# A transformer layer on one core: the layer norm spread over the slots of a group, its second half on GpSimd, and weights split more sparsely, most of them in the first feed-forward step

## The chip, the core and the metric

The kernel runs on one core of a Trainium2 chip. The core has five engines with queues of their own: TensorE (PE; its weight loads are shown as PEld), VectorE (DVE), ScalarE (ACT), GpSimd (POOL) and SyncE (SP, which here only issues transfers). They meet only at semaphores: an instruction waits until a count is reached, and all that stands behind it in the same queue waits too. The metric is the device time of one execution in microseconds (us); lower is better.

## The reference

One decoder layer on 32 sequences of 128 rows, 512 wide, 16 heads of 32, in float32:

```python
ln_out = layernorm(hidden_states, ln1_s, ln1_b)
qkv = ln_out @ w_qkv + b_qkv
...
ctx = merge_heads(attention(split_heads(q), split_heads(k), split_heads(v), ltor_mask))
x = hidden_states + (ctx @ w_ao + b_ao)
ln_out = layernorm(x, ln2_s, ln2_b)          # q from x, k and v from encoder_states
...
x = x + cross_out
ln_out = layernorm(x, ln3_s, ln3_b)
mlp_out = gelu(ln_out @ w1 + b1) @ w2 + b2
return x + mlp_out
```

with `layernorm(x) = (x - mean) * rsqrt(var + 1e-5) * scale + bias`, scores times 1/sqrt(32) and mask, and a softmax over 128 columns.

## The kernel before, in words

**Precision.** Each float32 operand of a projection is scaled and split into a high and a low float16 part, and each product is three passes (low x high, high x low, high x high). Splitting a 128 x 512 piece of a weight takes an ACT operation (high part, L842) and a DVE operation (low part, L1073), after a transfer of the piece into one of two staging buffers (`pass_piece`). A further visit of each piece, the look, finds the largest magnitude for the scale (L1061, L1065, L1069).

**Order of the work.** A group `g` is two sequences. Groups 0 to 15 are self-attention, 16 to 31 cross-attention; they form one software pipeline, written out by hand for each engine as `slot(g, n, cur, prev, nxt)` with eight slots `n` a group (slot = one sequence and four heads). Within a group slots 0 to 3 are sequence 0, 4 to 7 sequence 1. PE does in one slot the projections of the next group, the scores of this one, the transposes of the probabilities of two slots ago (L536, `transpose_probs`), the products with V and the output projection of the group before. The middle groups of each half are hardware loops (`Looped`), the others written out. Then the feed-forward part: eight steps of four sequences, 16 substeps `j` each, with its own queues; PE does `up(j)` and then `down(j - 2)`.

**A softmax's way through the engines.** DVE scales the scores (L855) and masks them with a running minimum (L865, four with their read-outs), ACT does the exponentials (L743), DVE the reciprocal of the sums (L874, `invert_sums`, two slots later), GpSimd the division (L1214, `normalise`), PE the transposes (L536), ACT the copy (L734). In each slot DVE's reciprocal of two slots ago stands behind what its queue holds of the slot before.

**The norm.** Group `g` works out the norm of group `g + 2`: `statistics` (L907) and `moments` (L911) on DVE, `root` on GpSimd (L1195, L1198), `centre` (L922: (x - mean) * scale) and `norm` (L931: times 1/deviation, plus bias) on DVE. Before the change all of it stands in slots 5, 6 and 7. The result is flipped by PE (L632) and split (L773, L889) for the next group's projections; a cross-attention group has the first of these flips in its slot 0.

**Other work of GpSimd.** Besides division and root it prepares the mask (L1207, L1209) and adds the bias row to the residual (L1222); that sum waits in `output_row` (L882) on DVE.

**Weights.** Self-attention's are split at the start, after `look_self` (L1018) and the spreading of the maxima through PE (`SPREAD_AT`). Cross-attention's 16 pieces are split in groups 12 and 13, the feed-forward part's 32 pieces in groups 27 to 30, one piece a slot (`visit`, `split_weights`). Groups 10 and 26 work out their scales, groups 14 and 30 load the new norm rows and scale them (`input_scales`).

## Time and profile before

| | us |
|---|---|
| median of 3 runs | 1839.23 (1834.67 to 1840.08) |
| profiled execution, its own time | 1837.03 |
| span of its profile | 1835.2 |
| busy: PE / DVE / ACT / POOL | 1708.2 / 1087.7 / 1040.2 / 532.2 |
| from the first scores (53.0) to the feed-forward part (1151.1) | 1098.1 |
| feed-forward part | 684.1 |

Busy time is a share of the whole span over stages that differ: in the feed-forward part PE has next to no gap, in the attention part it is one of four engines that wait for each other, and at the start it waits for weights. So the whole-span shares say little, and the stretches below are what to read. The granted clock of PE is 1.00 at 2.4 GHz and 0.50 at 1.2 GHz; a stretch's number is the mean.

### The profile page before, as it was taken

How to read it: one execution, taken by the hardware profiler on the slowest of the kernel's cores; microseconds unless marked ns; L12 is line 12 of the kernel's file. 1: busy time of each engine (PE TensorE's matmuls, PEld its weight loads, DVE VectorE, ACT ScalarE, POOL GpSimd, SP SyncE). 2: the span in 40 equal slices, each digit the busy share in tenths (PEclk: the TensorE clock that was granted, in tenths of full speed). 3: DMA queues.
4: the chain of work that ended last, by engine and by line, in shares of the span. 5: the costliest groups of instructions: out<-in, count | busy, mean ns of one | idle time of the engine just before them, and what ended most of it. 6: DMA issues, size and time to landing. Idle time of an engine off the chain costs nothing. (4 is left out here: it accounts for less than half of the span.)

```text
span 1835.2 us, 40075 instructions
## 1 busy us (share of the span) xinstructions
PE 1708.2 (93%) x13342; PEld 1038.6 (57%) x13342; DVE 1087.7 (59%) x3648; ACT 1040.2 (57%) x3138; POOL 532.2 (29%) x684
## 2 busy tenths in 40 slices
PE   3899999999898999999999886999999999999999
PEld 2566676766665766767666653444444444444444
DVE  6878787877866777878878784323232323333221
ACT  2677777768876777777778764323323232323332
POOL 1335344443443443434434432102020202020110
PEclk9899999999999999999999997999999999999999
DMA  4332222222321232332333330101101010102010
GB/s 146 109 103 78 86 91 89 81 64 81 108 84 50 74 113 96 99 99 89 99 97 119 110 110 30 52 8 61 51 18 57 11 57 11 63 6 69 0 46 23
DMA packets 83237, 130.31 MB, mean 71 GB/s; under 512 B 14144, under 2 KB 22336, under 8 KB 83136
## 3 DMA queue, kind: packets, MB, share of 16 engines
q1 hardware_dynamic: 83136, 129.04, 22.2%
q8 instruction: 55, 0.90, 0.2%
q14 instruction: 46, 0.38, 0.1%
HBM read 103.83 MB, written 25.17 MB: 70 GB/s over the span
## 5 line engine op out<-in xcount | busy, mean ns | idle before, releaser
L1214 POOL TENSOR_TENSOR a_p_s<-a_p_s,a_rcp 128x512 f32<-128x512 f32 x256 | 268.8, 1050 | 646.0 <-DVE a_rcp L874 646.0
L743 ACT ACTIVATE a_p_s<-a_t_s,a_mx 128x128 f32<-128x128 f32 x1024 | 398.5, 395 | 4.3 <-DVE a_mx L865 4.3
L1444 DVE SCALAR_TENSOR_TENSOR m_g_r<-m_g_t,up_by,m_g_r 128x512 f16<-128x512 f32 x128 | 102.7, 803 | 435.5 <-ACT m_g_r L1424 435.5
L1366 PE MATMUL m_ps_y<-w,m_g_r 128*128 128x512 f16 x1536 | 353.2, 379 | 0.0
L1354 PE MATMUL m_ps_h<-mlp_xT,w 128*128 128x512 f16 x1536 | 349.8, 379 | 1.7 <-PEq L399 1.7
L1354 PEld LDWEIGHTS m_ps_h<-mlp_xT,w 128*128 128x128 f16 x1536 | 150.2, 98 | 181.7 <-issue 2.2
L1366 PEld LDWEIGHTS m_ps_y<-w,m_g_r 128*128 128x128 f16 x1536 | 150.3, 98 | 176.5
L1407 ACT ACTIVATE m_g_t<-m_ps_h,bias_cols,back 128x512 f32<-128x512 f32 x128 | 99.6, 778 | 241.0 <-PE m_ps_h L1354 241.0
L865 DVE CUSTOM_DVE_ANT_0 a_t_s<-a_ps_s,a_m_add 128x128 f32<-128x128 f32 x1024 | 230.6, 280 | 6.4 <-DVE a_ps_s L855 6.1
L734 ACT COPY a_pT<-a_ps_t 128x512 f32<-128x512 f32 x256 | 149.3, 583 | 130.7 <-PE a_ps_t L536 130.6
L536 PE MATMUL a_ps_t<-ident,a_p_s 128*128 128x128 f32 x1024 | 159.5, 279 | 64.8 <-POOL a_p_s L1214 64.7
L855 DVE TENSOR_TENSOR a_ps_s<-a_ps_s,a_m_mul 128x512 f32<-128x512 f32 x256 | 177.1, 692 | 64.2 <-PE a_ps_s L527 61.4
L1424 ACT ACTIVATE m_g_r<-m_g_t,up_by 128x512 f16<-128x512 f32 x128 | 92.4, 722 | 206.0 <-PE m_ps_y L1366 204.5
L743 ACT ACTIVATION_READ_ACCUMULATOR a_p_s<-a_t_s,a_mx 128x1 f32 x1024 | 197.0, 192 | 0.0
L569 PE MATMUL a_ps_q<-w,a_cT 128*128 128x512 f16 x768 | 190.9, 391 | 5.7 <-ACT a_v_t L766 4.2
L557 PE MATMUL a_ps_q<-a_xT,w 128*128 128x256 f16 x1536 | 189.9, 274 | 3.2
L536 PEld LDWEIGHTS a_ps_t<-ident,a_p_s 128*128 128x128 f32 x1024 | 121.0, 142 | 107.9 <-POOL a_p_s L1214 86.4
L557 PEld LDWEIGHTS a_ps_q<-a_xT,w 128*128 128x128 f16 x1536 | 145.6, 98 | 34.4 <-DVE a_y_t L882 11.2
L1505 POOL TENSOR_TENSOR m_rstd<-m_mv,eps_t 128x1 f32<-128x1 f32 x28 | 5.4, 191 | 495.0 <-DVE m_mv L1461 495.0
L569 PEld LDWEIGHTS a_ps_q<-w,a_cT 128*128 128x128 f16 x768 | 73.0, 100 | 85.1 <-issue 14.2
L557 PE MATMUL a_ps_c<-a_xT,w 128*128 128x256 f16 x768 | 98.1, 279 | 4.8 <-DVE w L1163 4.8
L757 ACT ACTIVATE qk<-a_ps_q,bias_cols,back 128x256 f32<-128x256 f32 x128 | 72.2, 564 | 49.2 <-PE a_ps_q L557 47.7
(114 smaller groups left out, 2207.3 us busy)
## 6 DMA issues: line engine op xcount, KB each, us to landing
a_w_stage<-in_w SPq DMA_DIRECT2D x64, 256.0 KB, 3.1
a_x_t<-in_x SPq DMA_DIRECT2D x32, 256.0 KB, 2.6
a_res_t<-in_x SPq DMA_DIRECT2D x32, 256.0 KB, 2.9
x_after_self<-a_y_t SPq DMA_DIRECT2D x32, 256.0 KB, 2.0
a_w_stage<-in_ctx SPq DMA_DIRECT2D x32, 256.0 KB, 2.7
a_x_t<-x_after_self SPq DMA_DIRECT2D x32, 256.0 KB, 2.6
a_enc_t<-in_ctx SPq DMA_DIRECT2D x32, 256.0 KB, 3.6
a_res_t<-x_after_self SPq DMA_DIRECT2D x32, 256.0 KB, 2.9
```

What stands on the lines that cost most here:

```text
L536: last = nc.tensor.transpose(ps_t[:, j], p_s[:, n % 2, j], ident[:])
L557: last = nc.tensor.matmul((ps_c if unit == WK else ps_q)[:, 0:GB], weights(g, hw)[:, unit, kc, c * P:(c + 1) * P], xt[:, hx, kc], start=(k ...
L569: last = nc.tensor.matmul(bank, lhs(hx, kc), weights(g, hw)[:, unit, kc], start=(k == 0), stop=(k == 2 * n - 1))
L734: nc.scalar.copy(pT[:, n % KC], ps_t[:]).then_inc(s["pT_copied"], 1)
L743: last = nc.scalar.activation(p_s[:, n % 2, j], t_s[:, n % 2, j], ACT.Exp, scale=-1.0, bias=mx[:, n % 2, j:j + 1], accum_out=sums[:, n % 2 ...
L855: nc.vector.tensor_tensor(ps_s[:, :, c], ps_s[:, :, c], m_mul[:, b].unsqueeze(1).to_broadcast([P, HQ, P]), ALU.mult).then_inc(s["scaled"], 1)
L865: last = nc.vector.tensor_tensor_reduce(out=t_s[:, n % 2, j], in0=ps_s[:, j, c], in1=m_add[:, b], scale=-1.0, scalar=LEAST, op0=ALU.add, o ...
L1214: nc.gpsimd.tensor_tensor(p_s[:, n % 2], p_s[:, n % 2], rcp[:, n % 2].unsqueeze(2).to_broadcast([P, HQ, P]), ALU.mult).then_inc(s["normal" ...
L1354: last = nc.tensor.matmul(ps_h[j % 2][:], w1[hw][:, j // KC, kc, (j % KC) * P:(j % KC + 1) * P], xT[:, hx, kc], start=(k == 0), stop=(k == ...
L1366: last = nc.tensor.matmul(ps_y[b][:], g_r[:, j % 2, hg, b * P:(b + 1) * P], w2[hw][:, j // KC, j % KC], start=(j == 0 and x == 0), stop=(j ...
L1407: nc.scalar.activation(g_t[:, j % 2], ps_h[j % 2][:], ACT.Gelu_apprx_tanh, bias=bias_cols[:, UP, j:j + 1], scale=back[:, UP, 0:1]).then_in ...
L1444: nc.vector.scalar_tensor_tensor(out=g_r[:, j % 2, LO], in0=g_t[:, j % 2], scalar=up_by[:, SG:SG + 1], in1=g_r[:, j % 2, HI], op0=ALU.mult ...
```

## The change

**Norm.** In slot 0 the statistics, in 1 the moments, root on GpSimd in slot 2, centring in slots 4 and 6. The second half goes to GpSimd as two operations, in slots 5 and 7 (`norm` in GpSimd's queue; the first four norms, of groups 0 and 1, stay on DVE). The rows of x are fetched one slot earlier (slot 7 of the group before), once the centring has freed the buffer.

**Weights.** The cross weights are split one piece every second slot over groups 11 to 14. Of the feed-forward weights, ordered by the substep that needs them (`MLP_PIECES`), the first 12 are split every second slot in groups 27 to 29, the other 20 in the first feed-forward step, two a substep in `j` = 0 to 9; PE waits there for the pieces that it needs. At the start the look at K's weights and the splits of V and O move to earlier slots. The input scales move from slot 4 to slot 3.

```diff
-        slot_splits = {(-1, 3): (WK, WQ), (-1, 7): (WV, WO)}
+        slot_splits = {(-1, 3): (WK, WQ), (-1, 5): (WV,), (-1, 6): (WO,)}
         PIECES = [(u, c) for u in range(U) for c in range(KC)]
+
+        MLP_PIECES = [(st, u, c) for u in range(U) for st in (UP, DOWN) for c in range(KC)]
+        AHEAD = 3 * KC
...
-                for kind, first, number, start in (
-                        ("look cross", LOOK_CROSS, 16, -1), ("split cross", SPLIT_CROSS, 16, (NG - 4) * NS),
-                        ("split mlp", SPLIT_MLP, 32, (gN - 5) * NS)):
-                    k = g * NS + n - start
-                    if 0 <= k < number:
+                if 0 <= g * NS + n + 1 < 16:
+                    return "look cross", LOOK_CROSS + g * NS + n + 1, g * NS + n + 1
+                for kind, first, number, start in (("split cross", SPLIT_CROSS, 16, NG - 5),
+                                                   ("split mlp", SPLIT_MLP, AHEAD, gN - 5)):
+                    k = (g - start) * KC + n // 2
+                    if n % 2 == 0 and 0 <= k < number:
...
-            SPREAD_AT = {(-1, 3): 0, (-1, 6): 1}
+            SPREAD_AT = {(-1, 3): 0, (-1, 5): 1}
...
-                            sp.wait_ge(s["xn_done"], at(g * GB - GB + b + 1))
+                            sp.wait_ge(s["centred"], at(g * GB - GB + b + 1))
...
-                        if n == (0 if g != -1 else 2) and norms_ahead(g):
-                            load_x(g + 2, 0)
-                            load_x(g + 2, 1)
+                        if (g, n) == (-1, 2):
+                            load_x(1, 0)
+                            load_x(1, 1)
...
+                        if n == 7 and norms_ahead(g + 1):
+                            if isinstance(g, int) and g in (NG - 3, gN - 3):
+
+                                for b in range(GB):
+                                    sp.wait_ge(stored[b], 16 * (NG - 4 if g == NG - 3 else NG + 3))
+                            load_x(g + 3, 0)
+                            load_x(g + 3, 1)
...
-                        if n == 7 and ahead:
-                            norm(g + 2, 1)
...
-                        if n == 5 and ahead:
-                            statistics(g + 2, 0)
-                            statistics(g + 2, 1)
...
-                            moments(g + 2, 0)
-                            moments(g + 2, 1)
-                        if n == 6 and ahead:
-                            centre(g + 2, 0)
-                            norm(g + 2, 0)
-                            centre(g + 2, 1)
...
+                        if ahead and g != -1:
+                            norm_part(g + 2, n)
+                        elif ahead and n == 7:
+                            for k in range(NS):
+                                norm_part(1, k)
+
+                    def norm_part(g, n):
+                        if n == 0:
+                            statistics(g, 0)
+                            statistics(g, 1)
+                        if n == 1:
+                            dve.wait_ge(s["stats_done"], at(g * GB + 2))
+                            dve.sem_inc(s["stats_seen"], 1)
+                            moments(g, 0)
+                            moments(g, 1)
+                        if n in (4, 6):
+                            centre(g, (n - 4) // 2)
+                        if n in (5, 7) and not known(g, 2):
+                            norm(g, (n - 5) // 2)
...
+                    look_self((WK,), 0)
...
-                        if (g, n) in ((NG - 2, 4), (gN - 2, 4)):
+                        if (g, n) in ((NG - 2, 3), (gN - 2, 3)):
...
+                    def norm(g, b):
+
+                        k = g * GB + b + 1
+                        pool.wait_ge(s["centred"], at(k))
+                        pool.wait_ge(s["rstd_done"], at(k))
+                        nc.gpsimd.tensor_tensor(xn[:, b], xn[:, b], rstd[:, b].to_broadcast([P, H]), ALU.mult
+                                                ).then_inc(s["spread_out"], 1)
+                        pool.wait_ge(s["spread_out"], at(k - 2 * GB))
+                        nc.gpsimd.tensor_tensor(xn[:, b], xn[:, b], norm_row[:, 1], ALU.add).then_inc(s["xn_done"], 1)
...
-                        if n == 5 and norms_ahead(g):
+                        if n == (2 if g != -1 else 7) and norms_ahead(g):
                             root(g + 2, 0)
                             root(g + 2, 1)
+                        if n in (5, 7) and norms_ahead(g) and known(g, 0) and g != -1:
+                            norm(g + 2, (n - 5) // 2)
...
+            def split_here(j):
+
+                first = AHEAD + 2 * j
+                return range(first, min(first + 2, len(MLP_PIECES)))
...
+                    def pass_pieces(j):
+                        for k in split_here(j):
+                            unit_st, u, c = MLP_PIECES[k]
+                            no = SPLIT_MLP + k
+                            sp.wait_ge(stage_used, no - 1)
+                            sp.dma_start(w_stage[:, no % 2], units[unit_st][u][c * P:(c + 1) * P, :]
+                                         ).then_inc(stage_in[no % 2], 16)
...
+                        if j % KC == 0 and not known(g, 1):
+                            pe.wait_ge(stage_used, mlp_split(MLP_PIECES.index((UP, j // KC, KC - 1))))
...
+                            if not prev:
+                                for k in split_here(j):
+                                    unit_st, u, c = MLP_PIECES[k]
+                                    no = SPLIT_MLP + k
+                                    act.wait_ge(stage_in[no % 2], 16 * (no // 2 + 1))
+                                    nc.scalar.activation(w16[HOME[unit_st]][:, u, HI, c], w_stage[:, no % 2], ACT.Copy,
+                                                         scale=weight_scale(unit_st, u, up_by)).then_inc(w_hi_done, 1)
```

The order of the instructions shows it at three places. DVE, loop of the self-attention groups, slot 6 to slot 7, before (a_xn is the norm's buffer, a_cT the context):

```order
L874 RECIPROCAL a_rcp<-a_sums 128x4
...
L922 SCALAR_TENSOR_TENSOR a_xn<-a_x_t,a_mv,norm_row 128x512
L931 SCALAR_TENSOR_TENSOR a_xn<-a_xn,a_rstd,norm_row 128x512
L922 SCALAR_TENSOR_TENSOR a_xn<-a_x_t,a_mv,norm_row 128x512
L891 SCALAR_TENSOR_TENSOR a_cT<-a_ps_o,a_cT 128x512
L855 TENSOR_TENSOR a_ps_s<-a_ps_s,a_m_mul 128x4x128
L931 SCALAR_TENSOR_TENSOR a_xn<-a_xn,a_rstd,norm_row 128x512
L874 RECIPROCAL a_rcp<-a_sums 128x4
```

and now:

```order
L886 RECIPROCAL a_rcp<-a_sums 128x4
...
L903 SCALAR_TENSOR_TENSOR a_cT<-a_ps_o,a_cT 128x512
L934 SCALAR_TENSOR_TENSOR a_xn<-a_x_t,a_mv,norm_row 128x512
L867 TENSOR_TENSOR a_ps_s<-a_ps_s,a_m_mul 128x4x128
L886 RECIPROCAL a_rcp<-a_sums 128x4
```

Both uses of the second half and one centring are gone from between the masks of slot 6 and the reciprocal of slot 7. DVE, loop of the cross-attention groups, from the last mask of slot 0 to slot 1's reciprocal, before:

```order
L865 ISA a_mx 128x1
L889 TENSOR_TENSOR a_xT<-a_ps_c,a_xT 128x4x128
L855 TENSOR_TENSOR a_ps_s<-a_ps_s,a_m_mul 128x4x128
L882 SCALAR_TENSOR_TENSOR a_y_t<-a_ps_q,back,a_res_t 128x512
L874 RECIPROCAL a_rcp<-a_sums 128x4
```

and now:

```order
L877 ISA a_mx 128x1
L901 TENSOR_TENSOR a_xT<-a_ps_c,a_xT 128x4x128
L919 BN_STATS a_stat<-a_x_t 128x6 x2
L867 TENSOR_TENSOR a_ps_s<-a_ps_s,a_m_mul 128x4x128
L894 SCALAR_TENSOR_TENSOR a_y_t<-a_ps_q,back,a_res_t 128x512
L886 RECIPROCAL a_rcp<-a_sums 128x4
```

The statistics of two sequences stand ahead of slot 1's scaling, output row and reciprocal. GpSimd, loop of the self-attention groups, slot 7 and then slot 0 up to slot 1, before (a_p_s are the probabilities):

```order
L1214 TENSOR_TENSOR a_p_s<-a_p_s,a_rcp 128x512
L1207 TENSOR_TENSOR a_m_mul<-a_m_raw,scale_t 128x128
L1209 TENSOR_SCALAR a_m_add<-a_m_raw 128x128
...
L1214 TENSOR_TENSOR a_p_s<-a_p_s,a_rcp 128x512
L1207 TENSOR_TENSOR a_m_mul<-a_m_raw,scale_t 128x128
L1209 TENSOR_SCALAR a_m_add<-a_m_raw 128x128
L1222 TENSOR_TENSOR a_res_t<-a_res_t,bias_row 128x512
L1214 TENSOR_TENSOR a_p_s<-a_p_s,a_rcp 128x512
```

and now:

```order
L1239 TENSOR_TENSOR a_p_s<-a_p_s,a_rcp 128x512
L1232 TENSOR_TENSOR a_m_mul<-a_m_raw,scale_t 128x128
L1234 TENSOR_SCALAR a_m_add<-a_m_raw 128x128
L1221 TENSOR_TENSOR a_xn<-a_xn,a_rstd 128x512
L1224 TENSOR_TENSOR a_xn<-a_xn,norm_row 128x512
...
L1239 TENSOR_TENSOR a_p_s<-a_p_s,a_rcp 128x512
L1232 TENSOR_TENSOR a_m_mul<-a_m_raw,scale_t 128x128
L1234 TENSOR_SCALAR a_m_add<-a_m_raw 128x128
L1247 TENSOR_TENSOR a_res_t<-a_res_t,bias_row 128x512
L1239 TENSOR_TENSOR a_p_s<-a_p_s,a_rcp 128x512
```

The second sequence's norm stands behind slot 7's mask and ahead of slot 0's division.

## Rows read from the trace of the kernel before

**Rows 1.** Waits of PE in the whole execution: us in total, times, longest us.

```profile
PE a_ps_t L536 <- POOL a_p_s L1214: 64.7, 47, 5.3
```

**Rows 2.** Stretches: us, PE, PEld, DVE, ACT, POOL busy, granted clock, DMA.

```profile
116.80:370.80 254.00, 243.66 (x2497) 174.28 (x2496) 201.33 (x816) 192.48 (x689) 110.56 (x145) 1.00 0.27 87
370.80:541.10 170.30, 156.31 (x1561) 110.15 (x1561) 129.01 (x506) 129.94 (x449) 73.04 (x94) 0.98 0.28 85
...
646.40:910.30 263.90, 253.34 (x2561) 180.24 (x2560) 212.47 (x832) 202.18 (x705) 110.60 (x145) 1.00 0.31 100
910.30:1055.40 145.10, 131.85 (x1281) 92.57 (x1280) 112.30 (x414) 115.51 (x381) 59.13 (x76) 0.97 0.34 106
1055.40:1097.40 42.00, 35.42 (x321) 24.16 (x322) 33.48 (x119) 29.47 (x95) 13.25 (x16) 0.91 0.37 120
1097.40:1151.10 53.70, 34.92 (x256) 19.88 (x255) 26.32 (x101) 24.19 (x89) 15.75 (x19) 0.78 0.07 25
1151.10:1236.00 84.90, 84.26 (x398) 39.16 (x399) 25.18 (x36) 27.38 (x37) 10.05 (x12) 1.00 0.09 28
```

**Rows 3.** Timeline of DVE, group 7, slots 5 to 7: start, duration, what.

```profile
294.12 1.28 DVE L907 BATCH_NORM_STATS2 a_stat<-a_x_t 128x6 f32<-128x512 f32 x2
...
299.10 0.94 DVE L922 SCALAR_TENSOR_TENSOR a_xn<-a_x_t,a_mv,norm_row 128x512 f32<-128x512 f32 x1
300.07 1.64 DVE L931 SCALAR_TENSOR_TENSOR a_xn<-a_xn,a_rstd,norm_row 128x512 f32<-128x512 f32 x1
301.63 0.74 DVE L922 SCALAR_TENSOR_TENSOR a_xn<-a_x_t,a_mv,norm_row 128x512 f32<-128x512 f32 x1
...
303.49 0.74 DVE L931 SCALAR_TENSOR_TENSOR a_xn<-a_xn,a_rstd,norm_row 128x512 f32<-128x512 f32 x1
304.15 0.17 DVE L874 RECIPROCAL a_rcp<-a_sums 128x4 f32<-128x4 f32 x1
```

**Rows 4.** Timeline of PE, group 7, slot 7, to group 8, slot 1.

```profile
305.49 0.65 PE L536 MATMUL a_ps_t<-ident,a_p_s 128*128 128x128 f32 x4 [0.90 <-POOL a_p_s L1214]
306.07 1.17 PE L527 MATMUL a_ps_s<-qk 32*128 32x128 f32 x32
...
309.78 0.60 PE L536 MATMUL a_ps_t<-ident,a_p_s 128*128 128x128 f32 x4
...
312.81 0.60 PE L536 MATMUL a_ps_t<-ident,a_p_s 128*128 128x128 f32 x4
```

**Rows 5.** Timeline of GpSimd, group 7, slot 6, to group 8, slot 1.

```profile
299.44 1.71 POOL L1222 TENSOR_TENSOR a_res_t<-a_res_t,bias_row 128x512 f32<-128x512 f32 x1
304.39 1.04 POOL L1214 TENSOR_TENSOR a_p_s<-a_p_s,a_rcp 128x512 f32<-128x512 f32 x1 [3.24 <-DVE a_rcp L874]
...
306.72 1.04 POOL L1214 TENSOR_TENSOR a_p_s<-a_p_s,a_rcp 128x512 f32<-128x512 f32 x1 [0.66 <-DVE a_rcp L874]
...
308.35 1.27 POOL L1222 TENSOR_TENSOR a_res_t<-a_res_t,bias_row 128x512 f32<-128x512 f32 x1
310.97 1.04 POOL L1214 TENSOR_TENSOR a_p_s<-a_p_s,a_rcp 128x512 f32<-128x512 f32 x1 [1.35 <-DVE a_rcp L874]
```

**Rows 6.** Timeline of ACT, group 7, slot 7.

```profile
304.63 0.56 ACT L757 ACTIVATE qk<-a_ps_q,bias_cols,back 128x256 f32<-128x256 f32 x1
```

**Rows 7.** Timeline of DVE, group 21, slot 1.

```profile
749.69 0.17 DVE L874 RECIPROCAL a_rcp<-a_sums 128x4 f32<-128x4 f32 x1
```

**Rows 8.** Timeline of PE, group 21, slot 1.

```profile
751.25 0.60 PE L536 MATMUL a_ps_t<-ident,a_p_s 128*128 128x128 f32 x4
```

**Rows 9.** Groups by line: count | busy us, mean ns | idle before.

```profile
L1073 DVE SCALAR_TENSOR_TENSOR w<-a_w_stage,up_by,w 128x512 f16<-128x512 f32 x48 | 37.2, 774 | 11.1 <-ACT w L842 11.1
L842 ACT ACTIVATE w<-a_w_stage,up_by 128x512 f16<-128x512 f32 x48 | 34.2, 713 | 0.7 <-DMA a_w_stage<-in_w 0.7
```

**Rows 10.** DMA issues: count, KB each, us to landing.

```profile
a_w_stage<-in_w SPq DMA_DIRECT2D x64, 256.0 KB, 3.1
```

**Rows 11.** Timeline of DVE, the start.

```profile
20.87 4.60 DVE L1018 TENSOR_REDUCE most_self<-raw_wt 128x1 f32<-128x2048 f32 x2
```

More of the change, by code:

```diff
@@ L1013, in scale_norm, with look_self @@
                                                 ).then_inc(norm_scaled, 1)
[L1015 removed]
+                    def look_self(units_seen, last):
                         for u in units_seen:
@@ L1324, in steps @@
                             load_res(g, b)
-                        if nxt:
+                        if prev and nxt:
                             for b in range(MB):
                                 load_x(g + 1, b)
+                        elif nxt:
+                            for b in (0, 1):
+                                load_x(1, b)
+                            for j in range(6):
+                                pass_pieces(j)
+                            for b in (2, 3):
+                                load_x(1, b)
+                            for j in range(6, FC):
+                                pass_pieces(j)
                         if not prev:
```

44 lines of the change are left out of this document (23 added, 21 removed).

## The prediction

> **What bounds the kernel now.** I read the waits of TensorE (PE) first, then the table of stretches, then one plain group engine by engine. PE waits above all for one thing: the transposes of the probabilities (L536) wait 64.7 us for GpSimd's division (L1214) [rows 1]. The stretches show where time is left [rows 2]. In the first feed-forward step PE is busy 84.26 of 84.90 us at full clock, so only PE's work counts there. The plain self-attention groups 2 to 9 take 254.0 us, 31.75 each, PE busy in 243.7; the plain cross-attention groups 18 to 25 take 263.9, 32.99 each, PE busy in 253.3. Little can be had per plain group, but it repeats. Dense are the groups in which weights are split or scales worked out: 10 to 14 take 170.3 us where five plain ones take 158.8, 26 to 29 take 145.1 against 132.0, group 30 takes 42.0 against 33.0 at a mean clock of 0.91 (a mix of the levels 2.4 and 1.2 GHz), the tail (31 and the empty 32) takes 53.7 at 0.78.
>
> In a plain group (here 7) the wait has one place. In slot 7 PE is ready for the transposes but idles 0.90 us until 305.49 [rows 4]: GpSimd began their division at 304.39 [rows 5], behind VectorE's (DVE's) reciprocal at 304.15, which stood behind a burst of the norm, 0.94, 1.64 and 0.74 us from 299.10 on and 0.74 more just ahead of it [rows 3].
>
> **The change part by part.** *The burst goes.* In slot 6 DVE keeps one centring. Its low half of the context (0.68) must wait for ScalarE (ACT), which in turn waits for PE's products of that slot; I put it at 301.0, so that centring 0.74, scaling 0.68 and reciprocal follow at 303.0 instead of 304.15: 1.15 earlier, more than the 0.90. Next late is ACT: its copy of the last queries ends at 304.63 + 0.56 = 305.19 [rows 6], and the scores behind the transposes, now at 306.07 [rows 4], need it. A plain group gains 0.8.
>
> *The statistics come back elsewhere.* They take 1.28 us [rows 3] and now stand in slot 0, ahead of slot 1's scaling, output row and reciprocal. In a cross-attention group DVE has no idle time there: the reciprocal starts at 749.69, without a gap behind the output row [rows 7]; the division follows it as in group 7, 0.24 behind and 1.04 long [rows 3, 5], so up to 750.97; the transposes start at 751.25 [rows 8]. With 1.2 us more (1.28 less the overlap of starts) the division ends at 752.2: **a new wait of about 1.0 us in slot 1**, and 0.2 us lost a group, net. In a self-attention group the output row waits for PE anyway and no flip stands before it; the same division ends at 310.97 + 1.04 = 312.01 [rows 5], the transposes start at 312.81 [rows 4], and the reciprocal comes about 0.85 later: 0.1 lost, 0.7 gained, net. Plain groups: 8 x 0.7 - 8 x 0.2 = **4.0 us saved.** The rows of x that the statistics wait for are now fetched in slot 7 of the group before, behind a wait for slot 6's centring; behind them in SP's queue stand the next group's loads. I cost that at nothing: the cover is some 3 us up to the end of slot 0, and a later landing would hold DVE by the difference.
>
> *GpSimd does the second half.* Two operations for each of 64 norms (the first four stay on DVE): times a broadcast column, like the division (1.04), and plus a full row, like the residual's addition (1.27 alone, 1.71 beside a DVE operation on two SBUF tensors) [rows 5]. So 2.3 us, at most 3.4 with both held. What they wait for, centring and root, is done a slot before; queued behind is the next division, for which PE waits. In slot 5 there is room. In slot 7 of a self group: division 303.25 to 304.3, mask 0.6, norm 2.3 and hops, next division to about 308.5; its transposes, now at 309.78, come 0.88 earlier, at 308.9. 0.4 us are left (a cross group has 0.9, for the flip). I cost the norm there at nothing; at 3.4 it is 0.7 late.
>
> *A rule against it.* The rows show it first: DVE's half of the norm took 1.64 us beside a residual of 1.71 [rows 3, 5]; alone the two take 0.74 and 1.27. The Trainium skill (SBUF — State Buffer, Who interferes with whom) says that a DVE instruction with two SBUF inputs and a GpSimd instruction that reads SBUF share a port, which one of them holds for its whole length. By that rule the added GpSimd operations will stop a split, a centring or the small maximum of a look that meets them, in slots 5 and 7 above all. I take nothing for it, as DVE has there a microsecond up to the next scores; a hold that lands on the path costs up to 1.04, one operation's length.
>
> *Sparser splits.* A split is 0.774 us on DVE and 0.713 on ACT [rows 9]; none is saved. The cross weights go from 8 a group in 12 and 13 to 4 a group in 11 to 14. ACT's split in slot 7 stands ahead of the query copy that is next late, and part of slot 5's reaches it too: 305.19 + 1.0, so the scores start about where they do today, and a split group costs a plain one of today plus 0.3 with the wait in slot 1. Groups 10 and 14 keep chains of small scale operations, 1 us each by my choice. Groups 10 to 14: (31.05 + 1) + 3 x 32.05 + (32.05 + 1) = 161.3, **9.0 saved.** Of the feed-forward weights 12 pieces stay, four a group in 27 to 29: 3 x (33.0 + 0.2 + 1.0) + 33.4 for 26 with its chain = 136.0, **9.1 saved**, their low clock included, as the long waits shrink. Group 30 keeps only the input scales, now in slot 3: 33.2 + 2.1 of wait + 1.0 of low clock = 36.3, **5.7 saved**; the 2.1 is a choice between 0 (hidden) and today's idle 42.0 - 35.4 = 6.6. The new norm rows are fetched only after GpSimd's last norm; behind that wait SP holds one piece, and ACT waits for it once, under 1 us, which its room after the scores takes.
>
> *20 pieces in the first feed-forward step*, two in each of ten substeps of 84.26 / 16 = 5.3 us. ACT and DVE go from 27.4 and 25.2 busy to about 42 and 41 of 84.9 us [rows 2]. ACT waits for the piece, with the next gelu queued behind, which PE needs; DVE for ACT, with the next low half behind. One buffer's round is transfer 3.1 [rows 10] + 0.71 + 0.77 + 0.2 of signals = 4.8, under 5.3; a gelu may be three quarters of an up-and-down pair late, some 7.7 us, before PE stops. I take 1 us lost, as the first pieces queue behind six loads.
>
> *Start and tail.* The look at K's weights moves into a time when DVE waits for PE: half of 4.60 [rows 11], **2.3 saved**. The tail hangs on DVE, GpSimd, PE and ACT in turn: slots 5 to 7 lose 1.28 + 0.94 + 1.64 + 0.74 + 0.74 on DVE and get two centrings, 3.8 less, and GpSimd's second norm takes part back: **3 saved**. Groups 0, 1 and 15 to 17 lose **1.2** by the statistics in slot 0, most in 16, which also works out a bias there.
>
> **The sum.** 4.0 + 9.0 + 9.1 + 5.7 + 2.3 + 3 - 1.2 - 1 = 30.9. The profiled execution took 1837.0 us, of which 1806.1 remain. The median of the three runs is 1839.2, 0.12% above it: **1808**.
>
> **The rivals.** (a) The statistics are hidden after all, and no wait shows in slot 1: 14 cross groups gain 1.0 each, **1794**. For it: split groups do a split in slot 0 today; against: the rows without a gap. (b) GpSimd late at 3.4 a norm: 16 self groups lose 0.7, **1819**. For it: 0.4 us of room; against: mostly PSUM operations run on DVE there, beside which its addition took 1.27. (c) DVE held at the port, 1.04 on the path in each of 16 plain groups: **1825**. (d) The first feed-forward step starves: with 1.8 us more to land a piece the round is 6.6 against 5.3, 13 us in ten substeps less 7.7 of slack, and 5 for a lower clock, **1818**. (e) Slower: GpSimd becomes the bound. At x us a norm 16 groups lose x - 2.7 and 15 lose x - 3.2; that is 31 at x = 3.95, two operations at 1.97, beyond the 1.71 seen. At x = 4.4 the time is 1808 + 45 = **1853**. That the change doesn't act is no case: the burst is gone by the order itself.
>
> **How the numbers follow.** My forecast 0.50 (by itself 1796 to 1820: group 30 between 0 and 6.6, the tail between 0 and 8), (a) 0.19, (b) 0.11, (c) 0.07, (d) 0.07, (e) 0.06. The range takes in (a) with half of its neighbours' room and (c): **1785 to 1829**. Of the cases only (e) lies above 1833.7, where 0.3% begins, about what a measurement here can tell; with a share of (c) and (d) near it: faster 0.87, same 0.07, slower 0.06.
>
> **What would show it.** No wait of L536 in slot 7 of plain groups, one of about 1.0 us in slot 1 of cross groups and next to none in self groups; plain groups of 31.05 and 33.2 us; GpSimd's norm at 2.3 to 2.4; groups 27 to 29 at some 34 us and full clock; the first feed-forward step near 86. Waits of L536 in slot 0 would be (b), a DVE maximum of over 0.5 us (c), PE waiting for gelu (d); cross groups at 32.2 us (a).

## The result and the profile after

The changed kernel takes **1813.2 us** (median of four, 1812.3 to 1813.9) against 1838.3 of the kernel before: a ratio of 0.9866, with a 95% interval of 0.9848 to 0.9883. That is faster by 1.3%, and 5 us above the forecast of 1808. The profiled execution took 1812.3 us, its span 1810.4, which is 24.8 less than before.

The table of stretches, after (groups 2 to 9, 10 to 14, 15 to 17, 18 to 25, 26 to 29, 30, tail, first feed-forward step), answers to [rows 2]:

```profile
114.20:364.90 250.70, 244.07 (x2497) 174.10 (x2496) 187.14 (x800) 193.04 (x692) 143.51 (x177) 1.00 0.27 87
364.90:527.70 162.80, 154.80 (x1561) 109.68 (x1560) 120.47 (x495) 128.15 (x447) 90.99 (x111) 0.99 0.28 89
527.70:636.90 109.20, 100.63 (x973) 70.34 (x972) 65.70 (x288) 75.89 (x265) 53.58 (x67) 0.97 0.22 66
636.90:903.80 266.90, 254.10 (x2561) 179.99 (x2560) 198.97 (x817) 202.66 (x706) 143.14 (x177) 1.00 0.30 98
903.80:1037.20 133.40, 127.14 (x1281) 89.92 (x1280) 98.13 (x396) 107.33 (x365) 72.22 (x89) 1.00 0.30 91
1037.20:1074.80 37.60, 33.05 (x321) 23.36 (x320) 24.83 (x110) 25.43 (x89) 18.33 (x23) 0.95 0.24 75
1074.80:1126.40 51.60, 36.30 (x257) 20.38 (x256) 23.71 (x98) 23.64 (x88) 21.20 (x24) 0.74 0.08 26
1126.40:1211.00 84.60, 83.98 (x397) 39.01 (x398) 41.30 (x56) 40.14 (x57) 10.50 (x12) 1.00 0.28 91
```

Groups 15 to 17 took 105.3 before:

```profile
541.10:646.40 105.30, 97.60 (x973) 68.72 (x972) 73.77 (x294) 75.74 (x263) 42.30 (x53) 1.00 0.23 66
```

So the time came from groups 10 to 14 (7.5 us), 26 to 29 (11.7) and 30 (4.4), less from the start (2.6), the plain self groups (3.3), the tail (2.1) and the first feed-forward step (0.3). The plain cross groups lost 3.0 and groups 15 to 17 lost 3.9.

The waits of PE in the whole execution (us in total, times, longest us) show the exchange. The wait for GpSimd's division has halved (64.7 in [rows 1]), and two others have come up: the scores' for ACT, which stood at 0.7 us, once, and a projection's for the output row, which did not stand there:

```profile
PE a_ps_t L548 <- POOL a_p_s L1239: 31.2, 33, 4.5
...
PE a_ps_s L539 <- ACT qk L769: 7.4, 17, 1.1
PE a_ps_q L569 <- DVE a_y_t L894: 6.1, 2, 3.3
```

In slot 7 of a self group (the same place as [rows 4]) the transposes no longer wait; the scores behind them wait 0.40 us for ACT's copy of the last queries. PE, then ACT, then GpSimd, each from its timeline (start, duration, what):

```profile
300.06 0.60 PE L548 MATMUL a_ps_t<-ident,a_p_s 128*128 128x128 f32 x4
301.06 1.17 PE L539 MATMUL a_ps_s<-qk 32*128 32x128 f32 x32 [0.40 <-ACT qk L769]
```

```profile
300.26 0.56 ACT L769 ACTIVATE qk<-a_ps_q,bias_cols,back 128x256 f32<-128x256 f32 x1
```

```profile
300.45 1.04 POOL L1221 TENSOR_TENSOR a_xn<-a_xn,a_rstd 128x512 f32<-128x512 f32 x1
301.57 1.26 POOL L1224 TENSOR_TENSOR a_xn<-a_xn,norm_row 128x512 f32<-128x512 f32 x1
302.79 1.04 POOL L1239 TENSOR_TENSOR a_p_s<-a_p_s,a_rcp 128x512 f32<-128x512 f32 x1
```

GpSimd's norm lasts 2.38 us, as priced, and the next division follows it at once. In slots 0 and 1 of a cross group (20) DVE runs without a gap from the statistics to the reciprocal, and PE waits 0.80 us for the division behind it:

```profile
706.70 1.28 DVE L919 BATCH_NORM_STATS2 a_stat<-a_x_t 128x6 f32<-128x512 f32 x2
707.89 0.68 DVE L867 TENSOR_TENSOR a_ps_s<-a_ps_s,a_m_mul 128x512 f32<-128x512 f32 x1
708.48 0.74 DVE L894 SCALAR_TENSOR_TENSOR a_y_t<-a_ps_q,back,a_res_t 128x512 f32<-128x512 f32 x1
709.14 0.17 DVE L886 RECIPROCAL a_rcp<-a_sums 128x4 f32<-128x4 f32 x1
```

```profile
710.48 0.66 PE L548 MATMUL a_ps_t<-ident,a_p_s 128*128 128x128 f32 x4 [0.80 <-POOL a_p_s L1239]
```

### The profile page after: what moved, and what is told of

It is laid out like the page before. It is cut to its first block and busy times, and to the rows that moved or that the text cites. A ratio compares the mean times of both kernels' runs of the same rounds, so it can differ in the third digit from the quotient of the medians.

```text
span 1810.4 us, 40174 instructions
## 1 busy us (share of the span) xinstructions
PE 1702.9 (94%) x13342; PEld 1035.0 (57%) x13342; DVE 1030.0 (57%) x3584; ACT 1039.1 (57%) x3138; POOL 658.4 (36%) x812
## 3 DMA queue, kind: packets, MB, share of 16 engines
q1 hardware_dynamic: 83136, 129.04, 22.3%
```

## The experiments

The theory under test: taking the burst apart frees slot 7, up to the next late engine, ACT; the statistics are paid for in slot 1; the groups with splits gain by both halves of the change. Its rivals: GpSimd or the weights alone explain the time. Each kernel below was timed beside the kernel before (1836.7 to 1837.4 us in these comparisons).

| Kernel | us | ratio to before, 95% |
|---|---|---|
| norm as before, weights new (`burst`) | 1830.4 | 0.9951 to 0.9978 |
| norm new, weights as before (`dense`) | 1820.6 | 0.9898 to 0.9932 |
| second half on DVE (`dve2`) | 1816.0 | 0.9866 to 0.9902 |
| statistics in slot 2 (`st2`) | 1795.8 | 0.9759 to 0.9797 |
| scores' wait split (`qs`) | 1798.0 | 0.9777 to 0.9811 |
| input scales in slot 4 (`is4`) | 1810.2 | 0.9831 to 0.9865 |
| two more GpSimd operations a norm (`pad2`) | 1872.7 | 1.0173 to 1.0211 |
| four pieces a substep (`ffn4`) | 1835.8 | 0.9975 to 1.0000 |
| st2, qs, input scales in pieces (`best2`) | 1781.7 | 0.9682 to 0.9719 |
| best2, 24 pieces in the step (`best3`) | 1779.8 | 0.9674 to 0.9700 |
| best2, second half on DVE (`best2d`) | 1777.8 | 0.9664 to 0.9690 |

**The weights alone.**

```diff
-                            sp.wait_ge(s["centred"], at(g * GB - GB + b + 1))
+                            sp.wait_ge(s["xn_done"], at(g * GB - GB + b + 1))
...
+                        if n == 7 and late:
+                            norm(g + 2, 1)
...
+                        if n == 5 and late:
+                            statistics(g + 2, 0)
+                            statistics(g + 2, 1)
...
+                        if n == 6 and late:
+                            centre(g + 2, 0)
+                            norm(g + 2, 0)
+                            centre(g + 2, 1)
...
-                        if ahead and g != -1:
-                            norm_part(g + 2, n)
...
-                        if n == (2 if g != -1 else 7) and norms_ahead(g):
+                        if n == (5 if g != -1 else 7) and norms_ahead(g):
...
-                        if n in (5, 7) and norms_ahead(g) and known(g, 0) and g != -1:
+                        if False:
                             norm(g + 2, (n - 5) // 2)
```

> The changed kernel with the norm as before from group 0 on (statistics in slot 5, both centrings and the second half in slots 6 and 7, all on DVE, the rows of x loaded in slot 0, input scales in slot 4); the weights' schedule stays the new one. My theory: plain self groups go back to 31.77 and plain cross groups to 33.0, which nearly cancel (+3.7 and -3.0 over eight each); groups 11 to 14 lose about 1.2 each and 27 to 29 about 0.5 each, groups 15 to 17 win 3 back, the tail loses 2: about 1820. Rival A: the norm is all of the gain, and sparser splits alone leave the time within 5 us of 1838. Rival B: the sparser splits are all of it, and the norm was moved for nothing: 1813 or less.

Measured 1830.4, 17 us from 1813 where I had expected 7. Its stretches of groups 2 to 9, 10 to 14, 18 to 25 and 26 to 29:

```profile
117.30:371.30 254.00, 243.71 (x2497) 174.33 (x2496) 201.32 (x817) 192.41 (x689) 110.46 (x145) 1.00 0.27 86
371.30:546.30 175.00, 160.52 (x1561) 112.96 (x1560) 127.76 (x505) 128.81 (x449) 70.67 (x90) 0.95 0.27 82
652.60:916.40 263.80, 253.29 (x2561) 180.19 (x2560) 212.44 (x832) 202.02 (x705) 110.40 (x145) 1.00 0.31 100
916.40:1052.30 135.90, 126.25 (x1281) 90.10 (x1280) 103.60 (x404) 107.55 (x365) 56.54 (x73) 1.00 0.29 90
```

The plain groups go back to the times before, as expected. The miss is in groups 10 to 14: 175.0 us, more than the 170.3 of the dense schedule [rows 2]. In each of groups 11 to 13, which hold splits and the burst, PE waits 2.20 us in slot 7, and its work behind that wait is stretched (the 32 scores take 1.78 to 2.09 us, against 1.17 in [rows 4]), at a mean clock of 0.57 to 0.68 over the next 4 us, a mix of the two levels:

```profile
438.01 0.66 PE L544 MATMUL a_ps_t<-ident,a_p_s 128*128 128x128 f32 x4 [2.20 <-POOL a_p_s L1248]
438.60 1.78 PE L535 MATMUL a_ps_s<-qk 32*128 32x128 f32 x32
```

The kernel before waits as long at this place in groups 12 and 13, which hold its splits, at a clock of 1.00 behind the wait:

```profile
469.89 0.66 PE L536 MATMUL a_ps_t<-ident,a_p_s 128*128 128x128 f32 x4 [2.26 <-POOL a_p_s L1214]
```

So spreading 16 splits over four groups instead of two gave nothing as long as the burst stood there. PE's idle time in groups 10 to 14 is the same (14.5 us against 14.0); of the 4.7 us lost, 4.2 are PE's own work, 160.52 us against 156.31 for the same 1561 matmuls, and that is the clock. Why it fell here and not in the kernel before stays open.

**The norm alone.**

```diff
-        AHEAD = 3 * KC
+        AHEAD = 8 * KC
...
-                for kind, first, number, start in (("split cross", SPLIT_CROSS, 16, NG - 5),
-                                                   ("split mlp", SPLIT_MLP, AHEAD, gN - 5)):
-                    k = (g - start) * KC + n // 2
-                    if n % 2 == 0 and 0 <= k < number:
+                for kind, first, number, start in (
+                        ("split cross", SPLIT_CROSS, 16, (NG - 4) * NS),
+                        ("split mlp", SPLIT_MLP, AHEAD, (gN - 5) * NS)):
+                    k = g * NS + n - start
+                    if 0 <= k < number:
```

> The changed kernel with the weights split as before: the cross weights eight a group in groups 12 and 13, all 32 feed-forward pieces one a slot in 27 to 30, none in the first feed-forward step. The norm stays spread. My theory: part of the gain in the groups with splits belongs to each half of the change; with the dense schedule groups 12 and 13 go back to about 33 (31.6 now, 34.0 in the kernel before), 27 to 30 to about 36 each with some low clock (33.5 now, 37.2 before), and the first feed-forward step stays at 84.6: about +3 and +11 us, 1827. Rival A: the splits were never the cost, the burst was what they ran into; with the norm spread a dense schedule fits as well, 1814 to 1817. Rival B: the splits were all of it: 12 and 13 at 34.0, 27 to 30 at 37 with as many low stretches as before, 1832 or more.

Measured 1820.6, between theory and rival A. Groups 10 to 14, 26 to 29 and 30:

```profile
366.10:528.40 162.30, 153.77 (x1561) 108.41 (x1562) 118.42 (x495) 129.23 (x447) 92.03 (x111) 1.00 0.28 89
904.70:1042.00 137.30, 127.99 (x1281) 89.80 (x1280) 103.07 (x406) 113.88 (x374) 74.14 (x88) 1.00 0.35 112
1042.00:1085.60 43.60, 33.81 (x321) 23.47 (x320) 30.46 (x117) 29.81 (x97) 18.94 (x23) 0.96 0.34 113
```

With the norm spread, eight splits a group cost groups 10 to 14 nothing in the sum: 162.3 against 162.8. There rival A holds. Group by group (from scores to scores) the splits still have a price: groups 12 and 13 take 31.9 and 33.2 us with eight, 31.6 and 31.5 with four, and group 14, which holds none in `dense`, takes 34.05 against 36.0. For the feed-forward weights rival A doesn't hold: groups 26 to 30 take 180.9 against 171.0, and 6.0 of these 9.9 us lie in group 30, where eight splits and the input scales meet. The feed-forward step that took the 20 pieces lost nothing (84.6 against 85.0 here). The two halves of the change add up in total (16.8 and 7.0 apart, 25.1 together), but not stage by stage; both kernels keep what the change does at the start.

**GpSimd or spreading?**

```diff
-                        if n in (5, 7) and not known(g, 2):
+                        if n in (5, 7):
                             norm(g, (n - 5) // 2)
...
-                        if n in (5, 7) and norms_ahead(g) and known(g, 0) and g != -1:
+                        if False:
                             norm(g + 2, (n - 5) // 2)
```

> The changed kernel with the norm spread over the slots as it is, but its second half on DVE again, one operation (0.74 us in the trace of before) at the end of slots 5 and 7, nothing on GpSimd. My theory: what the change gains comes from taking the burst apart, not from the other engine. DVE stands idle in slot 7 from the end of its last reciprocal until the scores, 1.4 us in the changed kernel, and the 0.74 goes in there: plain groups at 31.3 and 33.4 as now, the time within 4 us of 1813. Rival: DVE has no room at these places, since the reciprocal of the next slot stands behind the added operation; each of 31 groups loses 0.5 to 0.7 us, half or more of the gain is gone, 1828 to 1835.

Measured 1816.0 (1813.6 to 1816.3), the theory. Plain groups are as in the changed kernel, and group 30 has the same wait at full clock:

```profile
117.50:367.70 250.20, 243.91 (x2497) 173.99 (x2496) 192.70 (x816) 192.97 (x691) 107.66 (x145) 1.00 0.27 87
639.70:906.60 266.90, 254.10 (x2561) 179.92 (x2560) 204.77 (x833) 202.77 (x706) 107.32 (x144) 1.00 0.30 98
1040.50:1076.70 36.20, 31.66 (x321) 22.52 (x320) 26.41 (x111) 25.52 (x91) 15.12 (x20) 1.00 0.25 78
```

What the change gains here is the spreading; the engine of the second half moves nothing that shows.

**The statistics elsewhere.**

```diff
+                        if ahead and g != -1 and n == 2:
+                            statistics(g + 2, 0)
+                            statistics(g + 2, 1)
                         if n == 2 and prev:
                             low_context(g - 1, 1)
...
-                        if n == 0:
+                        if n == 0 and not known(g, 2):
...
-                        if n == 1:
+                        if n == 3:
                             dve.wait_ge(s["stats_done"], at(g * GB + 2))
...
-                        if n == (2 if g != -1 else 7) and norms_ahead(g):
+                        if n == (4 if g != -1 else 7) and norms_ahead(g):
```

> The changed kernel with the statistics of two sequences in slot 2 instead of slot 0, between the masks and the low half of the context, the moments in slot 3, the roots in slot 4. There DVE stands idle for 1.37 us (it waits for ACT's copy of the context), and the two statistics take 1.28. My theory: the wait of 0.80 us that the transposes have in slot 1 of every cross-attention group comes from the statistics ahead of slot 1's reciprocal; it goes, the plain cross groups fall from 33.37 to about 32.6 us, the self groups stay at 31.3, and with some 15 cross groups the time falls by 11 to 12 us, to about 1802. Rival: the wait comes from GpSimd, which now carries 2.3 us more a norm and reaches the division late whatever DVE does: cross groups stay at 33.4 and the time at 1813. A second rival: slot 2 has no room either, the low half of the context comes late there, and the 0.8 reappears one slot further on: 1813 to 1818.

Measured 1795.8: the theory, and more of it. The plain stretches, groups 2 to 9 and 18 to 25:

```profile
115.40:364.20 248.80, 242.49 (x2497) 174.71 (x2496) 187.93 (x800) 193.01 (x691) 143.77 (x177) 1.00 0.28 88
631.00:889.70 258.70, 252.31 (x2561) 180.62 (x2560) 198.94 (x816) 202.43 (x706) 143.37 (x177) 1.00 0.31 102
```

A cross group falls by 1.02 us to 32.34, a self group by 0.24; the eight waits of 0.80 us in the cross groups are gone from PE's list. In slot 2 the statistics lie wholly in DVE's wait for the context, of which 0.63 is left:

```profile
703.32 1.28 DVE L919 BATCH_NORM_STATS2 a_stat<-a_x_t 128x6 f32<-128x512 f32 x2
705.23 0.69 DVE L903 SCALAR_TENSOR_TENSOR a_cT<-a_ps_o,a_cT 128x512 f16<-128x512 f32 x1 [0.63 <-ACT a_cT L809]
```

**The next late engine.**

```diff
-                        pe.wait_ge(s["k_copied"], at((g + 1) * KC))
-                        pe.wait_ge(s["q_copied"], at((g + 1) * KC))
+                        pe.wait_ge(s["k_copied"], at((g + 1) * KC - 1))
+                        pe.wait_ge(s["q_copied"], at((g + 1) * KC - 1))
...
                         for c in range(KC):
+                            if c == KC - 1:
+                                pe.wait_ge(s["k_copied"], at((g + 1) * KC))
+                                pe.wait_ge(s["q_copied"], at((g + 1) * KC))
```

> The changed kernel with the scores' wait split: the first 24 of the 32 score matmuls wait for three of the four copies of keys and queries, and only the last 8 for the fourth. My theory: after the norm's burst has left slot 7, the copy of the last queries on ACT is what ends last there, and PE idles 0.40 us for it in each group; the 24 matmuls take 0.88 us, more than the 0.40, so the wait goes, self groups fall from 31.31 to 30.9, cross groups from 33.37 to 33.0, and the 29 waits of the scores (7.4 us for ACT and 3.8 put down to issue) give 11 us: about 1802. Rival: the next slot has no room, because GpSimd's division of slot 0 stands behind the second norm, so that PE meets the same 0.4 at the transposes of slot 0: groups unchanged and 1813.

Measured 1798.0. The wait for ACT's copy is gone, and no wait took its place in slot 0: none of PE's waits in groups 2 to 9 is above 0.2 us. Groups 2 to 9 and 18 to 25:

```profile
116.80:363.80 247.00, 243.66 (x2497) 174.01 (x2496) 187.21 (x801) 193.30 (x689) 143.40 (x177) 1.00 0.28 88
631.80:895.00 263.20, 253.44 (x2561) 179.92 (x2560) 198.96 (x816) 203.05 (x705) 143.15 (x177) 1.00 0.31 100
```

**The input scales.**

```diff
-                        if (g, n) in ((NG - 2, 3), (gN - 2, 3)):
+                        if (g, n) in ((NG - 2, 4), (gN - 2, 4)):
```

> The changed kernel with the input scales in slot 4, behind the output row, instead of slot 3. In the changed kernel groups 14 and 30 take 36.0 and 37.6 us, with waits of PE of 2.88 and 3.25 us for the output row of slot 4, which stands behind the chain of 4.2 us. My theory: the chain costs where it holds what PE needs next; behind the output row it holds the reciprocal of slot 5, PE has an output projection and a projection of keys and queries to do meanwhile, and half of the waits goes: groups 14 and 30 at 34.5 and 36, 3 us off, 1810. Rival: the wait moves as a whole to the transposes of slot 5: 1813, or a little more.

My theory fell, by the trace of the execution of 1816.1 us. Groups 14 and 30 take 35.6 and 38.1 us (36.0 and 37.6 after). In group 14 a wait of 2.2 us is left of 2.88, and in group 30 it stands as a whole at the transposes of slot 5:

```profile
1066.99 0.65 PE L548 MATMUL a_ps_t<-ident,a_p_s 128*128 128x128 f32 x4 [3.34 <-POOL a_p_s L1239]
```

The median of 1810.2, in a spread of 1806.5 to 1816.1, shows no difference.

**GpSimd's room.**

```diff
+                        for i in range(2):
+                            if known(g, 3) or b > 0 or i > 0:
+                                pool.wait_ge(s["pad_done"], at((k - 2 * GB) * 2 - 2 + i))
+                            nc.gpsimd.tensor_tensor(pool_pad[:], xn[:, b], norm_row[:, 1], ALU.add
+                                                    ).then_inc(s["pad_done"], 1)
```

> The changed kernel with two more additions on GpSimd in each norm, into a buffer that nobody reads, ahead of the norm's own addition: 2 x 1.27 and about 0.1 of signals, a norm of 4.95 us instead of 2.3. It measures the room that GpSimd has in slot 7. The prediction's formula (a self group loses what the norm takes above 2.7, a cross group above 3.2) gives 16 x 2.25 + 15 x 1.75 = 62 us, 1875. From the trace after, a division of slot 0 ends 0.9 us (self) and 1.3 us (cross) ahead of its transposes, of which about 0.25 is the signal: the room is 0.7 and 1.1, each group loses 1.9 and 1.5 us, 53 us in all, 1866. Rival: the room is larger, because the norm's end in slot 7 is not what the next division waits for (it also waits for DVE's reciprocal): 1840 or less.

Measured 1872.7; the prediction's formula gave 1875. The sum is right by luck, for its parts are not: a plain self group takes 33.7 us, 2.3 more than in the changed kernel (2.25 by the formula), a plain cross group 34.5, only 1.1 more (1.75 by the formula), and 16 and 15 of these make 54 of the 59.5 us. PE's timeline of a self group, slots 6 and 0, and then of a cross group's slot 0:

```profile
318.61 0.66 PE L549 MATMUL a_ps_t<-ident,a_p_s 128*128 128x128 f32 x4 [0.73 <-POOL a_p_s L1245]
...
327.98 0.65 PE L549 MATMUL a_ps_t<-ident,a_p_s 128*128 128x128 f32 x4 [1.39 <-POOL a_p_s L1245]
...
755.05 0.66 PE L549 MATMUL a_ps_t<-ident,a_p_s 128*128 128x128 f32 x4 [0.95 <-POOL a_p_s L1245]
```

The norm grew by 2.65 us (two additions in 2.62 and their signals). From the scores of slot 7 to the transposes of slot 0 PE takes 1.56 us more than in the changed kernel in a self group (327.98 - 322.72 against 304.76 - 301.06) and 1.12 in a cross group (755.05 - 749.79 against 706.49 - 702.35). The listed waits are 0.17 less: where nothing is waited for, the rows overlap by about that much (302.16 + 2.76 against 304.76 in the changed kernel). So the room ahead of slot 0 was 2.65 - 1.56 = 1.1 us in a self group and 1.5 in a cross group, not 0.4 and 0.9. In slot 5, where I counted on room without a number, it was 1.8 in the same way.

**The feed-forward step's room.**

```diff
-                first = AHEAD + 2 * j
-                return range(first, min(first + 2, len(MLP_PIECES)))
+                first = AHEAD + 4 * j
+                return range(first, min(first + 4, len(MLP_PIECES)))
```

> The changed kernel with the 20 pieces of the first feed-forward step split four a substep in the first five substeps instead of two in ten. In the trace after, a piece passes through the two buffers every 2.2 us, a substep has 5.3 us of PE's work, and PE waits for nothing. My theory: the step is free because two pieces take 4.4 us of the 5.3; four take 8.8, ACT's next gelu comes 3.5 us later with each of five substeps, 17.5 in all, of which the prediction's slack of 7.7 hides a part: PE waits about 10 us, and a lower clock adds up to 5: 1823 to 1828. Rival: the slack is larger, because PE needs gelu only two substeps later, and the step stays near 85 us: 1813 to 1816.

Measured 1835.8, beyond both. PE's waits in that step:

```profile
PE m_ps_h L1406 <- ACT m_g_t L1461: 11.4, 4, 4.1
PE m_ps_h L1406 <- DVE w L1558: 3.5, 1, 3.5
```

They make 14.9 us; the one of 3.5 is for the pieces themselves. My 3.5 us a substep was too little. In ACT's timeline the gelus of substeps 0 and 5 start 48.3 us apart, against 20.7 in the kernel before (1153.91 and 1174.63), so the last of them comes 27.6 us late, 5.5 a substep:

```profile
1130.91 0.78 ACT L1461 ACTIVATE m_g_t<-m_ps_h,bias_cols,back 128x512 f32<-128x512 f32 x1 [1.55 <-PE m_ps_h L1406]
...
1179.22 0.76 ACT L1461 ACTIVATE m_g_t<-m_ps_h,bias_cols,back 128x512 f32<-128x512 f32 x1
```

The product that waits for that gelu is `up` of substep 7. It starts 51.9 us after the first one (1180.03 and 1128.12), against 31.1 in the changed kernel (1157.46 and 1126.38), 20.8 late. So 6.8 us of the delay were hidden: the slack is near the 7.7 of the prediction. The changed kernel already uses almost all of it. Its gelu of substep 2 comes 6.4 us late against the kernel before and ends at 1140.80 + 0.76 = 1141.56, and `up` of substep 4, which waits for it, starts at 1141.92.

The whole step, whose PE time was 83.98, and two of its products:

```profile
1128.10:1235.00 106.90, 91.33 (x395) 40.20 (x396) 39.32 (x56) 40.94 (x57) 10.05 (x12) 0.94 0.22 72
```

```profile
1142.14 4.24 PE L1406 MATMUL m_ps_h<-mlp_xT,w 128*128 128x512 f16 x12 [3.50 <-ACT m_g_t L1461]
...
1160.82 2.76 PE L1406 MATMUL m_ps_h<-mlp_xT,w 128*128 128x512 f16 x12 [1.09 <-ACT m_g_t L1461]
```

Behind a wait of 3.50 us the same twelve matmuls take 4.24 us, behind one of 1.09 us 2.76: the mean clock of 0.94 comes from the lower of the two levels behind the longer waits (0.61 to 0.64 over the product behind each of the four waits from 2.69 to 4.13 us, 1.00 behind the one of 1.09).

**Put together.** The statistics in slot 2, the scores' wait split, and the input scales in three pieces; then two variations of it, with the edits of the diffs above (`AHEAD = 2 * KC`, and the second half on DVE):

```diff
+                        if (g, n) in ((NG - 2, 2), (gN - 2, 2)):
+                            scale_norm(CROSS if g < NG else UP)
...
                         if (g, n) in ((NG - 2, 3), (gN - 2, 3)):
-                            input_scales(CROSS if g < NG else UP)
+                            scale_row(CROSS if g < NG else UP)
+                        if (g, n) in ((NG - 2, 6), (gN - 2, 6)):
+                            input_scales(CROSS if g < NG else UP)
```

> The statistics in slot 2, the scores' wait split, and the input scales in three pieces (the scale of the norm rows in slot 2 of groups 14 and 30, their multiplication in slot 3, the rest in slot 6; in these two groups the statistics stand in slot 3). If the waits removed are different ones, the gains add: 1813 less 17.4 for the statistics, less 15.2 for the scores, less about 5 for the waits of 2.88 and 3.25: 1776. Rival: with the transposes and the scores both earlier the next engine in the ring, DVE or GpSimd, holds PE in every group, and half of the second gain is lost: 1784 or more.

> The version with the statistics in slot 2, the split wait of the scores and the input scales in three pieces (1781.7 us), with 8 instead of 12 feed-forward pieces split ahead, in groups 27 and 28, and 24 in the first feed-forward step, two in each of twelve substeps. In that version groups 27 to 29 take 32.65 to 32.95 us and group 26, without splits, 31.70. My theory: group 29 without splits falls from 32.65 to about 31.8, and the feed-forward step still hides its pieces, since PE does not wait there with 20 of them: 0.9 us off, 1781, hardly to be told from no change. Rival: the pieces of the second block come too late for its first substep and PE waits there: 1785 or more.

> The same version of 1781.7 us with the second half of the norm on DVE at the end of slots 5 and 7 and nothing of it on GpSimd. In the changed kernel that exchange cost nothing in plain groups. My theory: here the statistics have taken DVE's idle 1.37 us of slot 2, not that of slots 5 and 7, so it costs next to nothing again: 1780 to 1786. Rival: with PE's waits for scores and transposes gone DVE is next late, and each of 31 groups loses 0.3 us or more: 1791 or more; then GpSimd is worth its place only in the faster version.

Measured 1781.7, 1779.8 and 1777.8. The first lies between its theory and its rival, the other two are within each other's spread, so neither the four pieces nor the engine of the second half makes a difference that shows here. Groups 2 to 9, 18 to 25 and 30 of the first:

```profile
115.00:360.00 245.00, 241.91 (x2497) 174.70 (x2496) 187.82 (x801) 192.01 (x689) 142.97 (x177) 1.00 0.28 89
625.90:880.90 255.00, 251.67 (x2561) 180.60 (x2560) 198.83 (x816) 201.69 (x705) 143.19 (x177) 1.00 0.32 103
...
1010.90:1044.20 33.30, 31.32 (x320) 22.44 (x319) 24.61 (x110) 25.11 (x88) 18.31 (x23) 1.00 0.28 85
```

PE's idle time in a plain group is down to 3.1 / 8 = 0.4 us, and the gains of `st2` and `qs` add (self 31.34 to 30.63, cross 33.36 to 31.88). Group 30 falls from 37.6 to 33.6 (from scores to scores; the row above begins 0.3 us later) where the chain is cut in pieces; group 14, which holds splits too, takes 35.1 against 34.5 in `st2`, so the pieces gain nothing there. All three are 1.7 to 2.0% faster than the changed kernel.

## Why the prediction was right

| Stretch | forecast, us | measured, us |
|---|---|---|
| plain self groups 2 to 9 | -5.6 | -3.3 |
| plain cross groups 18 to 25 | +1.6 | +3.0 |
| groups 10 to 14 | -9.0 | -7.5 |
| groups 26 to 29 | -9.1 | -11.7 |
| group 30 | -5.7 | -4.4 |
| tail | -3 | -2.1 |
| start to group 1, groups 15 to 17 | -2.3 + 1.2 | -2.6 + 3.9 |
| first feed-forward step | +1 | -0.3 |
| sum | -30.9 | -25.0 |

The other stretches, later steps of the feed-forward part, take 599.4 us after 599.2. The stretches miss by 0.3 to 2.7 us each. That groups 26 to 29 and the feed-forward step err the other way takes 4 us off the error of the sum, which is luck.

**The burst.** The mechanism was right, the gain a little too high. With the statistics out of the way (`st2`) self groups take 31.10 and cross groups 32.34 us, 0.65 below the kernel before; I had put 0.8. The step that was mis-sized is "next late is ACT": I set its copy's end, 305.19, against the scores at 306.07, and left out the signal between them. The trace after has it: the copy ends at 300.82 and the scores start at 301.06, 0.24 later, and 0.88 - 0.24 = 0.64.

**The statistics.** The place and the price in cross groups were right: 0.80 of listed wait and 1.02 us a group against 1.0, so rival (a), in which they are hidden, describes `st2` and not this kernel. That `st2` takes 1795.8 us where (a) says 1794 is partly luck: (a) starts from 1808 instead of 1813 and takes off 14 us instead of 17.4. A self group pays 0.24 and not 0.1; PE counts as busy in most of it (244.07 us against 242.49 in `st2`, over eight groups). Together the plain groups gave 0.3 us instead of 4.0.

**GpSimd.** The price of 2.3 was right and hidden, as forecast; (b) and (e) didn't come. The room behind the norm was larger than I read (`pad2`: 1.1 and 1.5 us for 0.4 and 0.9). In the trace after, the division of a self group's slot 0 ends at 303.83 and its transposes start at 304.76, 0.93 later; the hand-over takes 0.14 of that (in `pad2` from 327.84 to 327.98), so 0.8 was free. The other 0.3 came with the change itself: in `pad2`, where PE has just waited in slot 6, the norm starts 0.90 us ahead of the scores of slot 7 (321.82 and 322.72) instead of 0.61 (300.45 and 301.06).

**The rule on the shared port.** It holds in the rows: the splits take 1022 ns on average in the changed kernel and 783 in `dve2`, where GpSimd has no norm. The difference lies where the norm stands: in groups 11 and 12 the splits of slots 1 and 3 take 0.75 and 0.74 us, those of slots 5 and 7 take 1.01 and 1.62 (0.75 and at most 0.83 in `dve2`). The Trainium skill (SBUF — State Buffer, Who interferes with whom) says that a DVE instruction with two SBUF inputs contends with a GpSimd instruction that reads SBUF. A split has two, and the traces agree. These splits ended no wait of PE, so the 28 x 0.24 = 6.7 us cost next to nothing (groups with splits take 0.2 and 0.1 us more than plain ones, below), as the forecast took it, and (c) didn't come. The line's groups of the changed kernel and of `dve2`:

```profile
L1087 DVE SCALAR_TENSOR_TENSOR w<-w_stage,up_by,w 128x512 f16<-128x512 f32 x28 | 28.6, 1022 | 26.5 <-ACT w L854 26.5
```

```profile
L1087 DVE SCALAR_TENSOR_TENSOR w<-w_stage,up_by,w 128x512 f16<-128x512 f32 x28 | 21.9, 783 | 24.6 <-ACT w L854 24.6
```

**What I missed.** In slot 3 the input scales stand ahead of slot 4's output row, and group 14 pays 2.88 us for it, as group 30 does. I priced that for group 30 and gave group 14 one microsecond. Groups 15 to 17 lost 3.9 instead of about 1: with the statistics in slot 2 they take 106.0 us (`st2`), so 3.2 of it goes with the statistics in slot 0, low clock behind the waits included. Each of the two is some 3 us beyond the forecast; half of group 14's is offset by the groups 11 to 13, below (94.7 us for 96.15).

**Sparser splits.** Groups 10 to 14 gave 7.5 of 9.0 us and 26 to 29 gave 11.7 of 9.1, by other sizes than I wrote. I let a group with splits cost 1.0 more than a plain one, because ACT's split in slot 7 stands ahead of the query copy. The three groups 11 to 13 and the three groups 27 to 29 show 0.2 and 0.1:

```profile
397.00:491.70 94.70, 91.98 (x937) 65.23 (x936) 70.81 (x289) 78.23 (x273) 54.85 (x67) 1.00 0.28 86
936.80:1037.20 100.40, 95.50 (x961) 67.39 (x960) 75.11 (x295) 82.17 (x277) 54.39 (x67) 1.00 0.30 93
```

For the cross weights the spread norm alone does it (`dense`), and the sparser splits give nothing in the sum; for the feed-forward weights each half alone gives most of it (137.3 in `dense`, 135.9 in `burst`, 133.4 together). Group 30 gave 4.4 of 5.7; its wait for the input scales is 3.25 instead of 2.1.

**The feed-forward step and the start.** The 20 pieces were free (84.6 against 84.9), and (d) didn't come, but by little. The slack that I gave as 7.7 is 6.8 by `ffn4`, and the latest gelu of the changed kernel uses 6.4 of it. Three quarters of one up-and-down pair, as the prediction has it, would be 3.9 us; what stands between a gelu and the product that waits for it is three products of 2.59 us, less the gelu's own 0.76. The start can't be judged: up to group 2 the profiled execution takes 114.2 us against 116.8, but `dense` and `is4`, whose start is the same code, take 115.5 and 117.4.

## What to carry to other kernels

Where an engine's burst holds a chain, take it apart first, and put the pieces where that engine waits for another one, not into the first slot that comes: the same 1.28 us cost 1.0 in slot 0 and nothing in slot 2. A gain ends at the next late engine plus its signal, so the signal belongs into the subtraction. Spreading the work that collides with a burst over more groups does not replace that: while the burst stood, it left PE's idle time in groups 10 to 14 as it was (14.5 us against 14.0). A step that shows no wait may have little left: the free feed-forward step had used 6.4 of 6.8 us.

## What the runs showed of the hardware

- The clock fell after waits of 2.20 us in `burst` (slot 7 of groups 11 to 13, a mean of 0.57 to 0.68 over the next 4 us), and did not fall after two of 2.26 us at the same place in the kernel before (groups 12 and 13, 1.00 over the next 4 us). In group 30 it did not fall in `dve2` after a wait of 3.25 us, and did in the changed kernel after one of the same length (0.95): 36.2 against 37.6 us for the same work. A dip costs about 1.4 us there, and whether it comes differs between two kernels with the same wait.
- In `ffn4` 14.9 us of waits lengthen the step by 22.3 us (106.9 against 84.6). PE is busy in it for 91.33 us instead of 83.98, so a third of the price of these waits is the clock behind them.
